# Unread bf16 matmuls on TensorE beside the layer norms of a two-layer decoder

### Which function is being tuned?

```python
x = _layernorm(x + _L0_attn_ref(x, ...))                      # gated delta rule, 16 heads, has a norm of its own
x = _layernorm(x + _L0_xattn_ref(x, ctx_1024, ctx_1024, ...)) # mLSTM, 4 heads, gates from [q, k, v]
x = _layernorm(x + _L0_ffn_ref(x, ...))                       # 14 experts, one per token, 128 -> 256 -> 128
x = _layernorm(x + _L1_attn_ref(x, ...))                      # linear attention, 8 heads
x = _layernorm(x + _L1_xattn_ref(x, ctx_1024, ctx_1024, ...)) # softmax attention, 16 heads
x = _layernorm(x + _L1_ffn_ref(x, ...))                       # 128 -> 512 -> 512 -> 512 -> 128
```

### Which lines change?

`idle_matmul` multiplies the bf16 identity with columns of another constant tile into a PSUM bank that nobody reads then. `idle_beside_norm` issues one such matmul of 256 columns for each step of VectorE, from `lead` steps ahead of a norm's beginning. It is called ahead of the transposes of five layer norms (`NORM` gives the norm's number, the PSUM bank, the lead and the count; the fifth call stands in `pe_linear`). Eight more matmuls stand in the mLSTM's gates, ten beside the operations on its running maxima, and eight of 512 columns ahead of the first expert segments, behind the wait for the sorted tokens.

```diff
@@ -318,9 +318,12 @@
                     done(e.scalar_tensor_tensor(h, u, 1.5, h, ALU.add, ALU.mult), wait=False)
                 done(e.scalar_tensor_tensor(y, u, 1.5, y, ALU.add, ALU.mult))
 
+        norm_began = []
+
         def norm_stats(src, stats_taken, first, last):
 
             e = nc.vector
+            norm_began.append(steps["n"])
             if not stats_taken:
                 for n in range(first, last):
                     done(e.bn_stats(stats[:, n, :], src[:, n, :]), wait=(n == last - 1))
@@ -348,6 +351,16 @@
             for n in range(4 * h, 4 * h + 4):
                 done(e.bn_stats(stats[:, n, :], zN[:, n, :]), wait=(n == NT - 1))
 
+
+        def idle_matmul(e, bank, cols):
+
+            e.matmul(ps[:, bank, 0:cols], ident_bf, cb[:, P:P + cols], start=True, stop=True)
+
+        def idle_beside_norm(e, norm, bank, lead, n_steps):
+
+            for i in range(n_steps):
+                e.wait_ge(v, norm_began[norm] - lead + i)
+                idle_matmul(e, bank, S)
 
         turns = {"pe": 0, "act": 0}
 
@@ -646,9 +659,12 @@
 
         EARLY = {}
 
+        NORM = {0: (1, 3, 8, 28), 1: (2, 3, 8, 36), 3: (5, 0, 0, 20), 4: (6, 5, 0, 20)}
+
         def turn(n_before):
 
             def pe(e):
+                idle_beside_norm(e, *NORM[n_before])
                 pe_turn(xN, ln_out, NT * n_before)
 
             def act(e):
@@ -706,6 +722,7 @@
         t_ps = sem("t_ps")
         h_sb = sem("h_sb")
         NXH = NB * XH
+        maxima_began = []
 
         def pool_mlstm(e):
             e.wait_ge(fs_ok, 1)
@@ -752,6 +769,7 @@
 
             e.wait_ge(va_ok, 3)
             e.wait_ge(m_ok, 1)
+            maxima_began.append(steps["n"])
             done(e.tensor_scalar(mT[:, 1, :], mT[:, 0, :], -1.0, None, ALU.mult))
             done(e.tensor_copy(m3[0:16, :], mT[:, 1, :]))
             done(e.tensor_tensor(mT[:, 1, :], mT[:, 1, :], m3[0:16, :], ALU.subtract))
@@ -863,6 +881,12 @@
                     e.wait_ge(xt_sb, 1 + n // 4)
                 m = e.matmul(ps[:, 4, 8 * n:8 * n + 8], xT[:, n * P:(n + 1) * P], wg[:, 0, :], start=True, stop=True)
             m.then_inc(gate_x, 1)
+            e.wait_ge(gf_ok, 1)
+            for i in range(4):
+                idle_matmul(e, 3, S)
+            e.wait_ge(qz_ok, 1)
+            for i in range(4):
+                idle_matmul(e, 3, S)
             e.wait_ge(lf_ok, 1)
             e.matmul(ps[:, 4, 64:80], K("causal")[:, 0:P], lf[:, 0, :], start=True, stop=True)
             e.matmul(ps[:, 4, 80:96], K("causal")[:, P:2 * P], lf[:, 0, :], start=True, stop=False)
@@ -873,6 +897,10 @@
             e.wait_ge(m_ok, 1)
             e.transpose(ps[:, 5, 256:272], mT[:, 0, 0:P], K("ident")[0:16, 0:16])
             e.transpose(ps[:, 5, 272:288], mT[:, 0, P:S], K("ident")[0:16, 0:16]).then_inc(mN_ps, 1)
+            for i in range(5):
+                e.wait_ge(v, maxima_began[0] + i)
+                for k in range(2):
+                    idle_matmul(e, 3, S)
             e.wait_ge(m3_ok, 1)
             e.wait_ge(qz_ok, XH)
 
@@ -1022,6 +1050,9 @@
             EARLY["pe_keys"](e)
             e.wait_ge(kf_ok, 1)
             e.wait_ge(eid_ok, 1)
+            e.wait_ge(sorted_out, 16 * NT)
+            for i in range(8):
+                idle_matmul(e, 4, 2 * S)
 
             def turn_in(s):
                 if s % G3 == 0:
@@ -1184,6 +1215,7 @@
 
         def pe_linear(e):
 
+            idle_beside_norm(e, 3, 5, 8, 24)
             pe_turn(xN, ln_out, NT * 2, halves=(0,))
             e.wait_ge(xt_sb, 5)
             e.wait_ge(ld_l1, 16 * N_L1)
```

### What did one profiled run look like?

The page is one execution under the profiler, slowest core; times in us unless marked ns, Lnnn a source line. Parts: engine busy times, 40 slices in busy tenths (PEclk is TensorE's granted clock), DMA queues, the critical chain, the costliest instruction groups (busy, mean ns, idle before and its releaser), DMA issues.

```text
span 490.1 us, 7683 instructions
## 1 busy us (share of the span) xinstructions
PE 312.3 (64%) x2887; PEld 197.7 (40%) x2887; DVE 255.8 (52%) x822; ACT 157.7 (32%) x275; POOL 106.8 (22%) x135
## 2 busy tenths in 40 slices
PE   1930256704499052498088845388888759999992
PEld 0520244603387050387056633124444344444462
DVE  2589644276648953164365767597674173100005
ACT  4797111000355011154031072105666714221110
POOL 1059994022000005777500001600000000000000
PEclk9975555555599655599669958559999989999997
DMA  8997300350000200610100051630400000000001
GB/s 147 250 192 190 84 5 4 56 204 0 1 0 2 75 0 33 167 49 19 43 1 1 2 80 18 67 32 3 66 3 2 1 1 1 1 0 1 0 0 43
DMA packets 33652, 22.62 MB, mean 46 GB/s; under 512 B 6263, under 2 KB 31231, under 8 KB 33424
## 3 DMA queue, kind: packets, MB, share of 16 engines
q1 hardware_dynamic: 32688, 21.07, 20.4%
q0 software_dynamic: 928, 1.06, 0.7%
HBM read 16.17 MB, written 5.13 MB: 43 GB/s over the span
## 4 chain that ended last, share of the span: by engine, by line
PE 52%; DVE 27%; DMA 8%; issue 5%; POOL 3%; ACT 2%; SPq 1%; DVEq 1%; ACTq 0%; POOLq 0%
PE ps L1805 11%; PE ps L1525 4%; PE ps L1560 3%; DVE work L398 3%; PE ps L558 3%; PE ps L363 3%; PE ps L1548 2%; DVE S L539 2%; DVE ps L405 2%; POOL y_tok L1005 2%; PE ps L1232 2%; PE ps L891 2%; PE ps L588 2%; DMA W<-in_W0T 2%; PE ps L577 2%
## 5 line engine op out<-in xcount | busy, mean ns | idle before, releaser
L1805 PE MATMUL ps<-work,arena 128*128 128x512 f32 x128 | 55.1, 592 | 0.0
L1627 ACT ACTIVATE work<-ps 128x512 f32<-128x512 f32 x64 | 36.0, 597 | 36.6 <-PE ps L1548 36.3
L363 PE MATMUL ps<-cst,xNe 128*128 128x128 f32 x40 | 10.6, 433 | 57.2 <-DVE xNe L336 57.2
L1680 DVE TENSOR_REDUCE mS<-ps 128x2 f32<-128x512 f32 x64 | 40.0, 680 | 12.0 <-PE ps L1525 12.0
L1805 PEld LDWEIGHTS ps<-work,arena 128*128 128x128 f32 x128 | 24.3, 190 | 30.6 <-issue 30.4
L347 DVE TENSOR_TENSOR zN<-ps,xNe 128x512 f32<-128x512 f32 x4 | 2.8, 688 | 63.2 <-PE ps L1814 59.7
L372 ACT COPY xT<-ps 128x512 f32<-128x512 f32 x10 | 5.8, 585 | 83.1 <-PE ps L363 83.1
L363 PEld LDWEIGHTS ps<-cst,xNe 128*128 128x128 f32 x40 | 7.1, 179 | 60.1 <-issue 38.3
L1831 ACT ACTIVATE work<-ps,fsc 128x512 f32<-128x512 f32 x16 | 10.3, 687 | 45.9 <-PE ps L1805 45.9
L1000 POOL DMA_INDIRECT xs_scr<-xNe,pos x8 | 7.9, 989 | 76.3 <-DVE pos L1106 74.2
L570 PE MATMUL ps<-cst,zN 32*128 32x32 f32 x64 | 5.2, 406 | 27.7 <-ACT work L475 27.7
(11 more groups left out here) (307 smaller groups left out, 755.9 us busy)
## 6 DMA issues: line engine op xcount, KB each, us to landing
w<-in_w SPq DMA_DIRECT2D x1, 1792.0 KB, 16.6
w<-in_w SPq DMA_DIRECT2D x2, 896.0 KB, 10.2
xs_scr<-zero SPq DMA_DIRECT2D x1, 1354.5 KB, 13.1
arena<-xs_scr SPq DMA_DIRECT2D x3, 451.5 KB, 4.9
arena<-in_h1T SPq DMA_DIRECT2D x1, 1024.0 KB, 5.6
arena<-in_h2T SPq DMA_DIRECT2D x1, 1024.0 KB, 7.8
work<-in_b SPq DMA_DIRECT2D x1, 896.0 KB, 4.1
k_scr<-work SPq DMA_DIRECT2D x4, 192.0 KB, 2.5
```

Source lines behind the costliest of these rows:

```text
L363: nc.tensor.transpose(ps[:, banks[h], (n % 4) * P:(n % 4 + 1) * P], src[:, n, :], K("ident")).then_inc(xt_ps, 1)
L1627: e.activation(Pb[:, t % 8, :], ps[:, lbank(t), :], ACT.Exp).then_inc(ap_sb, 1)
L1680: e.tensor_reduce(mS[:, b % 2, 4 * hp + f:4 * hp + f + 3:2], ps[:, SBANK[s % 3], :].rearrange("p (h k) -> p h k", h=2), AX.X, ALU.max, neg ...
L1805: i = e.matmul(ps[:, j % 8, :], wt[:, k, m * P:(m + 1) * P], src[:, blk, k, :], start=(k == 0), stop=(k == 3))
```

### What were the times without the change?

| | before |
|---|---|
| median of 3 runs | 490.82 us |
| the profiled execution's own time | 491.93 us |
| its span in the trace | 490.1 us |
| TensorE matmul (PE) busy | 312.3 us, 64% |
| VectorE (DVE) busy | 255.8 us, 52% |
| ScalarE (ACT) busy | 157.7 us, 32% |
| GpSimd (POOL) busy | 106.8 us, 22% |
| mean granted TensorE clock | 0.779 |
| chain of waits, by engine | PE 52%, DVE 27%, DMA 8%, issue 5%, POOL 3% |

### What was expected?

Each stage was taken to start cold: TensorE waits for VectorE's norm, then runs at 1.2 GHz. Terms of about 14 us, less a quarter to a third for the clock's rise, gave 480.5 us, range 474 to 487.

### Faster or slower?

The kernel now needs 1.6% less time.

| | before | after |
|---|---|---|
| median | 490.9 us (490.5 to 491.36) | 483.42 us (480.73 to 484.19) |
| ratio, 95% interval | | 0.9838, 0.9807 to 0.987 |
| the profiled execution / its span | 491.93 / 490.1 us | 482.9 / 481.0 us |
| PE busy, matmul instructions | 312.3 us, 2887 | 331.8 us, 3040 |
| DVE busy | 255.8 us | 255.7 us |

A forecast was written before the change was run, and what follows sets the result against it.

The forecast's parts named there:

- the allowance for the clock's rise: Over all terms: a quarter to a third taken off, since a low clock must first rise when the unread matmuls begin.
- the transposes gain little: Behind each norm: transposes stay paced by VectorE, which needs 2.14 us for eight normalised tiles; about 0.3 us a turn.
- Gates: mLSTM gate matmuls behind the first norm: 3.25 us when cold, about 1.8 us off.
- the turn: The transposes behind each norm: about 0.3 us gained a turn.
- Router: Router matmuls behind the second norm: 3.33 us when cold, about 1.8 us off.
- ranks: The ranks, named with the router: 0.6 us off.
- Softmax queries: Query projection of the softmax attention, one 512-column projection: 0.9 us off.
- feed-forward: The feed-forward's two 512-column projections: 1.8 us off.
- Small matmuls and first heads of the mLSTM: Small matmuls and first three heads behind the gates: about 2.5 us off if the clock lasts.
- Expert segments: Expert segments: about 1.5 us off.
- The step that failed: linear attention: Query and key projections of linear attention: from 3.78 to 1.91 us, so 1.9 us off.
- The way to the other side: Clock doesn't rise; 28 unread matmuls last 5.9 us, ahead of the transposes; at four or five places about 495 us. Slower: 0.07.

### Why the prediction came out right

**The main cause is TensorE's clock.** The change brought 490.9 to 483.42 us. With every unread matmul still in its place but cut to 8 columns the kernel took 490.89 us against 492.07 of the kernel before on the same chip, no gain (ratio 0.9985, 0.9949 to 1.002), and its gates and router took 3.25 and 3.32 us, the cold durations, where the full change has 1.75 and 1.94. So neither the extra instructions nor their waits matter, only that the array streams while VectorE works through a norm, and the real work behind it finds 2.4 GHz instead of 1.2.

**Point by point.** The prediction added up 14 us from the cold work behind each norm, took off a quarter to a third for the rise of the clock, and gave 480.5 us within 474 to 487. It came to 7.5 us, of a forecast 10.4; the mechanism was right and some terms too large. That the total came as near as it did is partly luck: in the profiled execution the terms fell short by 6 us, and 2.7 of these are linear attention's, which the allowance for the clock's rise was not made for.

- That the transposes gain little because VectorE paces them (2.14 us for eight scalings) was right. It held in the other direction too: at the second norm the unread matmuls put off the first transpose by 0.7 us, and the last one still ended 0.4 us behind the last scaling (0.5 before). With four fewer at either norm the kernel took 483.84 us and neither stretch was shorter.
- Gates: 1.8 us plus 0.3 for the turn forecast, 1.35 measured. Router: 1.8 plus 0.3 forecast, 1.5 measured; ranks 0.6 forecast, 0.5 measured, but 0 to 0.1 in three of the five traces with the change or nearly all of it.
- Softmax queries, 0.9 forecast, 0.91 measured; feed-forward, 1.8 forecast, 1.77 measured. There the clock is up already when the 20 matmuls begin. With these two places alone the kernel took 489.15 us against 491.05, a ratio of 0.9942 (0.9911 to 0.9972), and both terms stood to a tenth of a microsecond. Whether all of the 0.91 us lasts isn't shown: a transfer by DMA follows, and from the queries to the first scores behind it six traces with the 20 took 11.2 to 11.9 us, two without 12.0 and 11.5. The 0.3 us a turn beside each term didn't show: the turn ended by VectorE's pace.
- Small matmuls and first heads of the mLSTM, 2.5 us "if the clock lasts": 2.2 measured, by another way. The clock didn't last; it fell at 121.9 us, with eight unread matmuls run in between, and rose again at 128.8, 0.6 us behind the end of the ten beside the running maxima. The small matmuls gained nothing, the heads all of it. In four traces with these ten the heads took 33.9 to 35.3 us, in four without 35.9 to 36.4, so the term is 0.6 to 2.5 us by the execution.
- Expert segments, 1.5 us forecast, 0.66 measured (0.4 to 1.2 in the five traces). The unread matmuls there start cold, and the clock rose 1.2 us behind the first segment's first layer; from the first scattered segment on GpSimd needs 1.28 us for each of 21, so only the head start counts.
- **The step that failed: linear attention.** It put the cold first projections (3.78 us) on the path and took 1.9 us off. They did fall to 1.98 us, but the second half's norm on VectorE ends later: the stretch took 15.89 us before and 16.71 after, since the clock fell again at 244.8 us, right behind TensorE's wait for that half, and the eight value projections took 2.08 us instead of 1.16. Without the 24 unread matmuls there, and with the cold projections back at 3.78 us, it took 15.2 us, just as in three traces with them. The chain of waits before had shown the projections because they ended last by a little: the second half's transposes there started 12.6 us behind the residual sum, 11.4 with warm projections and 11.8 in the run without the 24, so at most 1.2 of the 1.9 us could be won.

The Trainium skill, "TensorE: Matmul & The Clock Gate", Part 1, says that the throttled clock is the default and activity releases it; the run with 8 columns agrees, with 3.25 us for the gates at 0.50.

**The way to the other side** was that the clock stays low and the unread matmuls run into the real work. Their price was right (5.74 us for 28, 5.9 forecast), but the clock rose at 115.1 us of the profiled execution, half a microsecond ahead of the first transpose.

**What stays open:** the value of single places below a microsecond. The full kernel's runs reach from 480.73 to 484.19 us, and the runs that change one place (485.2 us without the 24 ahead of linear attention, 484.3 without the 18 in the mLSTM, 482.25 with ten more in linear attention's gap) have intervals that overlap each other.

### What carries over to other kernels?

Where TensorE idles beside a norm and the work behind it runs cold, compare one line at both clocks in the trace, and count only what ends last: price the second-last engine too, since a halved projection is worth little if another half's norm ends later. Keeping a clock that is up is cheap and came out alike in all six traces that have it (20 matmuls, 0.9 us at the softmax queries, 1.7 to 1.8 at the feed-forward; in two of the six the clock fell beside the feed-forward's norm even so, and was up again before the transposes). Lifting one from the lower level comes late, 2.9 to 6.0 us behind the start of an unbroken run of unread matmuls over the places and traces of this kernel, and gives more or less from one execution to the next. To show that the clock is the cause, keep the instructions and take their columns away.

### What did the runs show that was not expected?

The clock's rise isn't tied to the work alone. With the same instructions up to the end of the mLSTM it rose 0.7 us behind the first head in one execution and 3.6 us in another, and in linear attention it fell in one execution and stayed up in three, one of which had ten more unread matmuls there. The Trainium skill, "TensorE: Matmul & The Clock Gate", Part 1, calls the monitor's window free-running, so that the transition depends on where the work falls in it, and puts the scatter at 500 ns either way. These traces show a moment that varies between executions, but by 3 us.

A stretch that the profile books as busy need not lift the clock: from 305.9 to 320 us the score matmuls of the softmax attention run at 0.50 in the kernel after the change, busy for 5.00 of 5 us in the slice at 310 us, and so they did before. In that stretch VectorE takes a maximum of each pair of them, 16 in 9.66 us, and the 32 matmuls take 9.15.
